# Local attention layers: the shifted input of a step in two buffers, in a loop body of two steps

**Profiler page.** The page is one execution under the profiler, slowest core; times in us unless marked ns, Lnnn a source line. Parts: engine busy times, 40 slices in busy tenths (PEclk is TensorE's granted clock), DMA queues, the critical chain, the costliest instruction groups (busy, mean ns, idle before and its releaser), DMA issues. The chain is left out here.

```text
span 1200.4 us, 45155 instructions
## 1 busy us (share of the span) xinstructions
PE 1089.2 (91%) x17811; PEld 875.6 (73%) x17822; DVE 912.8 (76%) x2068; ACT 828.1 (69%) x2261; POOL 606.3 (51%) x541
## 2 busy tenths in 40 slices
PE   7676999986899999999999999999999999999975
PEld 3553555554778888888888888888888888888843
DVE  4865877764888878888888888888888888888822
ACT  2116888763667777777787777778777777877753
POOL 3314644442555655556656556555556655545620
PEclk9788999998999999999999999999999999999985
DMA  3002000002433444335434344344443444334300
GB/s 98 1 1 98 2 1 0 0 0 67 112 99 102 125 120 114 99 103 136 114 100 116 108 135 118 87 112 129 127 106 99 106 129 125 105 101 109 96 24 17
DMA packets 159340, 103.23 MB, mean 86 GB/s; under 512 B 14080, under 2 KB 157568, under 8 KB 159296
## 3 DMA queue, kind: packets, MB, share of 16 engines
q1 hardware_dynamic: 159296, 102.64, 31.8%
HBM read 70.49 MB, written 25.82 MB: 80 GB/s over the span
## 5 line engine op out<-in xcount | busy, mean ns | idle before, releaser
L1234 POOL TENSOR_TENSOR la_qk<-la_qk,la_rn 128x512 f32<-128x512 f32 x192 | 200.1, 1042 | 262.6 <-ACT la_rn L1307 261.0
L1224 POOL TENSOR_TENSOR la_qk<-la_t 128x512 f32<-128x512 f32 x192 | 245.1, 1276 | 101.6 <-DVE la_t L1182 101.6
L1049 PE MATMUL psum<-la_Wqkv,la_xs 128*128 128x256 f32 x768 | 203.8, 388 | 35.0 <-DMA la_xs<-Z 23.4
L1181 DVE TENSOR_TENSOR la_t<-psum,la_tab 128x512 f32<-128x512 f32 x192 | 132.6, 690 | 82.6 <-PE psum L1049 80.3
L1049 PEld LDWEIGHTS psum<-la_Wqkv,la_xs 128*128 128x128 f32 x768 | 141.4, 190 | 64.9 <-issue 34.7
L1256 ACT COPY la_V<-psum 128x256 f32<-128x256 f32 x192 | 71.0, 370 | 114.5 <-PE psum L1054 113.9
L1190 DVE TENSOR_REDUCE la_sf<-la_sq 128x8 f32<-128x512 f32 x192 | 130.2, 678 | 15.1 <-ACT la_sq L1278 15.1
L1278 ACT ACTIVATE la_sq<-psum 128x512 f32<-128x512 f32 x192 | 114.1, 594 | 34.9 <-DVE la_t L1182 25.7
L1182 DVE TENSOR_TENSOR la_t<-psum,la_tab 128x512 f32<-128x512 f32 x192 | 130.7, 681 | 0.0
L1054 PEld LDWEIGHTS psum<-la_Wqkv,la_xs 128*128 128x128 f32 x768 | 117.4, 193 | 10.3
L1054 PE MATMUL psum<-la_Wqkv,la_xs 128*128 128x128 f32 x768 | 118.2, 277 | 0.0
(11 more groups left out here) (195 smaller groups left out, 2353.4 us busy)
## 6 DMA issues: line engine op xcount, KB each, us to landing
la_VW<-la_VD SPq DMA_DIRECT2D x384, 128.0 KB, 2.8
la_VD<-la_V SPq DMA_DIRECT2D x96, 256.0 KB, 2.1
la_Wqkv<-in_la_wqkv SPq DMA_DIRECT2D x48, 192.0 KB, 2.9
la_Wo<-in_la_wo SPq DMA_DIRECT2D x48, 64.0 KB, 2.4
la_W<-in_la_w SPq DMA_DIRECT2D x6, 341.0 KB, 3.2
la_xs<-Z SPq DMA_DIRECT2D x24, 64.0 KB, 1.9
la_xf<-Z SPq DMA_DIRECT2D x24, 64.0 KB
la_xs<-Z SPq DMA_DIRECT2D x24, 63.8 KB, 2.1
```

Of the source, the lines that this page charges most:

```text
L1049: o = nc.tensor.matmul(ps[0][:, i * 2 * P:(i + 1) * 2 * P], xs[:, i * P:(i + 1) * P], Wqkv[:, p, 0:2 * P], start=True, stop=True)
L1181: nc.vector.tensor_tensor(t1[a][:, :], ps[0][:, :], tab[:, bass.ds(j // B * 2 * HALF, HALF)], ALU.mult).then_inc(s["t1"], 1)
L1224: nc.gpsimd.tensor_tensor(swap(qk[p % 4]), swap(t1[a]), swap(t2[a])[:, :, ::-1, :], ALU.add).then_inc(s["rot"], 1)
L1234: nc.gpsimd.tensor_tensor(heads(qk[p % 4][:, :]), heads(qk[p % 4][:, :]), bc(rn[a][:, :], LD), ALU.mult).then_inc(s["qk"], 1)
```

**Timings so far.**

| what | value |
|---|---|
| time, median of 3 runs | 1195.89 us (1193.72 to 1202.44) |
| profiled execution, its time / its span | 1202.21 us / 1200.4 us |
| TensorE matmul busy, over the span | 1089.2 us (91%) |
| VectorE / ScalarE / GpSimd busy | 912.8 / 828.1 / 606.3 us |
| 392 to 1108 us (20 steps): TensorE busy, granted clock | 695.08 of 716.00 us, 1.00 |
| TensorE's idle time ahead of the projections (L1049), ended by the xs transfer | 23.4 us |
| xs transfer, median from issue to landing | 1.9 us (lower half), 2.1 us (upper half) |
| instruction packets, queue 8 / queue 14, over the span | 28 (0.46 MB) / 16 (0.13 MB) |
| instruction packets from 430 to 1100 us | 1 |

**Reference program.**

```python
for i in range(6):
    x = attn_layer(shift_tokens(x), Wqkv[i], q_scale[i], k_scale[i], Wo[i]) + x   # 16 heads of 64, windows of 32
    x = ffn_layer(shift_tokens(x), ln_g[i], ln_b[i], W1[i], b1[i], W2[i], b2[i]) + x
```

**Change tried.** xs becomes two buffers, used by even and odd steps in turn. SyncE no longer waits for the last value projection (`vps`) before it fetches the next step's xs; it waits for x2 of step j-3, from the fourth step on. In the first step it waits for X itself. The loop's body becomes two steps, so that the buffer's number is fixed in the code, and the fourth step is written out ahead of the loop.

```diff
-    xs = sb("xs", [P, T])
+    xs = [sb(f"xs{i}", [P, T]) for i in range(2)]
...
     def run(eng, slot):
-        for j in range(3):
+        for j in range(4):
             for p in range(PAIRS):
-                slot(j, p, lambda d: PAIRS * j + p >= d, j >= 1, j >= 2, False)
-        with eng.Fori(3, STEPS) as j:
-            for p in range(PAIRS):
-                slot(j, p, lambda d: True, True, True, True)
+                slot(j, j % 2, p, lambda d: PAIRS * j + p >= d, j >= 1, j >= 2, j >= 3)
+        with eng.Fori(2, STEPS // 2) as two:
+            for e in range(2):
+                for p in range(PAIRS):
+                    slot(2 * two + e, e, p, lambda d: True, True, True, True)
...
-        def step(j, c, after, first=False):
+        def step(j, c, after, first=False, fed=True):
             for n in range(GROUPS):
                 if n == 3:
                     if not first:
                         sp.wait_ge(s["x1"], j)
                         shifted(xf, (c - 1) % B, s["xf_in"])
-                    sp.wait_ge(s["vps"], PAIRS * j + PAIRS)
-                    shifted(xs, (c + 1) % B, s["xs_in"])
+                    if first:
+                        sp.wait_ge(s["x0"], 1)
+                    if fed:
+                        sp.wait_ge(s["x2"], j - 2)
+                    shifted(xs[(c + 1) % 2], (c + 1) % B, s["xs_in"])
                 values(j, n)
                 after(n)
...
         for j in range(B - 1):
-            step(j, j, nothing, first=(j == 0))
+            step(j, j, nothing, first=(j == 0), fed=False)
...
-        def slot(j, p, live, front, mid, late):
+        def slot(j, e, p, live, front, mid, late):
...
-                    o = nc.tensor.matmul(ps[0][:, i * 2 * P:(i + 1) * 2 * P], xs[:, i * P:(i + 1) * P], Wqkv[:, p, 0:2 * P], start=True, stop=True)
+                    o = nc.tensor.matmul(ps[0][:, i * 2 * P:(i + 1) * 2 * P], xs[e][:, i * P:(i + 1) * P], Wqkv[:, p, 0:2 * P], start=True, stop=True)
```

More of the change, by code:

```diff
@@ L928, in run @@
     def run(eng, slot):
-        for j in range(3):
+        for j in range(4):
             for p in range(PAIRS):
-                slot(j, p, lambda d: PAIRS * j + p >= d, j >= 1, j >= 2, False)
-        with eng.Fori(3, STEPS) as j:
-            for p in range(PAIRS):
-                slot(j, p, lambda d: True, True, True, True)
+                slot(j, j % 2, p, lambda d: PAIRS * j + p >= d, j >= 1, j >= 2, j >= 3)
[3 more added lines that the diff above has]
+                    slot(2 * two + e, e, p, lambda d: True, True, True, True)
         for p in range(PAIRS):
-            slot(STEPS, p, lambda d: p < d, True, True, True)
+            slot(STEPS, 0, p, lambda d: p < d, True, True, True)
         for p in range(PAIRS):
-            slot(STEPS + 1, p, lambda d: False, False, True, True)
+            slot(STEPS + 1, 1, p, lambda d: False, False, True, True)
         for p in range(PAIRS):
-            slot(STEPS + 2, p, lambda d: False, False, False, True)
+            slot(STEPS + 2, 0, p, lambda d: False, False, False, True)
     @block.sync
@@ L1053, in slot @@
                 for i in range(TILES):
-                    o = nc.tensor.matmul(ps[1][:, i * P:(i + 1) * P], xs[:, i * P:(i + 1) * P], Wqkv[:, p, 2 * P:3 * P], start=True, stop=True)
+                    o = nc.tensor.matmul(ps[1][:, i * P:(i + 1) * P], xs[e][:, i * P:(i + 1) * P], Wqkv[:, p, 2 * P:3 * P], start=True, stop=True)
                 o.then_inc(s["vps"], 1)
@@ L1153, in _ @@
         dve.wait_ge(la["tabs"], 4 * DEPTH)
-        nc.vector.memset(xs[64:P, 0:1], 0.0)
+        for a in xs:
+            nc.vector.memset(a[64:P, 0:1], 0.0)
         nc.vector.memset(xf[64:P, 0:1], 0.0)
@@ L1157, in _, with slot @@
             nc.vector.memset(a[:, :, 1], 1e-24)
-        nc.vector.tensor_scalar(xs[0:64, :], X[0:64, 0:T], 1.0, None, ALU.mult).then_inc(s["xs0"], 1)
-        nc.vector.tensor_scalar(xs[64:P, 1:T], X[64:P, 0:T - 1], 1.0, None, ALU.mult).then_inc(s["xs0"], 1)
-        def slot(j, p, live, front, mid, late):
+        nc.vector.tensor_scalar(xs[0][0:64, :], X[0:64, 0:T], 1.0, None, ALU.mult).then_inc(s["xs0"], 1)
+        nc.vector.tensor_scalar(xs[0][64:P, 1:T], X[64:P, 0:T - 1], 1.0, None, ALU.mult).then_inc(s["xs0"], 1)
+        def slot(j, e, p, live, front, mid, late):
             k = PAIRS * j + p
```

**After the run.** Slower: a run takes 3.1% more time than it did.

The changed kernel takes 1239.26 us in the median of 4 runs (1228.07 to 1246.96) against 1197.12 us of the kernel before in the same session: 1.031 times as long, 95% interval 1.027 to 1.036. The ratio leaves out the run of 1246.96 us, which fell in a slower state of the chip. The profiled execution took 1228.07 us, with a span of 1226.3 us. First, from the page of the changed kernel: span, busy time, instruction queues, the first projections (L1056, which was L1049) and the xs transfers.

A forecast was written before the change was run, and what follows sets the result against it. TensorE was taken to set the pace in the local layers, at 35.8 us a step. Gains of 2.8 us in step 0 and 20 x 0.05 us at loop turns, 3.8 us in sum, took 1195.9 to 1192 us, between 1184 and 1206.

The forecast's parts named there:

- xs, the shifted input of the attention, goes out at best 0.1 us earlier: SyncE, steady local-layer steps: xs still stands behind the x1 wait and two xf issues, so goes out at best 0.1 us earlier.
- xs lands as before: TensorE, ahead of a step's first projection: xs lands near 710.3 as before, and the idle 0.75 us stay.
- A turn of the loop falls into the 0.75 us: TensorE, loop turns, 9 in place of 20: hidden in the wait for xs, so little gain, 20 x 0.05 us.
- Without a wait for x1 in step 0: SyncE, step 0: xs can go at 309.84 and not 312.21, 2.4 us earlier; gain put at 2.8 us.
- The other side: Loop body twice as long may be fetched again in 10 passes, about 2 us each: 1212 us; slower by over 1%: 0.17.

**Why the prediction was wrong.**

The prediction was 1192 us, between 1184 and 1206, with 69% for "within 1%"; measured were 1239.26 us, 3.1% slower. **The main cause: TensorE's loop body of two steps no longer stays on the chip.** Its instructions, 13 packets of 16 KB, are fetched again in each pass: 116 instruction packets against 1 between 430 and 1100 us. With the doubled body on TensorE alone, one buffer and the old wait, the kernel took 1245.06 us; with the doubled bodies on the three other engines alone, 1197.59 us. With fewer and larger matmuls (on wrong windows), which shorten TensorE's program to an estimated 112 KB for two steps, no such packet came between 500 and 1030 us and the body of two steps took as long as that of one (ratios to the kernel before 1.0291 and 1.0285). The length of the body costs the time, and not the two steps in it.

The Trainium skill, "Runtime: NRT & Kernel Launch", section "Instruction fetch mechanics", states 128 KiB of instruction memory for TensorE, filled in blocks of 16 KiB. The traces agree: packets of 16 KB, a body of 13 of them fetched anew, one of some 112 KB not, one of 160 KB again. The section also states that a taken branch stalls when its target is not in the current window of two pages. The stall at each turn of the long body agrees; the window of two pages does not: the body of one step, half of 13 packets or 104 KB, turned without a packet. Here the measurement decides.

Point by point:

- *xs, the shifted input of the attention, goes out at best 0.1 us earlier, since its issue stands behind the wait for x1 (attention added to X) and the two issues of xf, the other shifted input.* Right. xs follows xf by 1.24 us in both kernels. The wait that the change takes away was never the last one in a steady step; the second buffer is bought and not used. When xs was moved ahead of the wait for x1, its wait did vanish, and the changed kernel took 1215.38 in place of 1239.26 us.
- *xs lands as before, and TensorE's idle time of 0.75 us ahead of each step stays.* Wrong. The idle time ahead of a step grew to 1.6 to 2.9 us, and the landing from 2.1 to 3.2 us in the median. xs is spread over the DMA engines and has landed when the last has. At one boundary nearly all of it had moved by 751 us, while a trickle of one packet at a time went on to 752.4, from the end of an instruction packet of 1.65 us on. The late xs is all of the loss at the boundary inside the body, 1.1 us in the mean: there the wait vanished with an earlier xs although the instruction packets stayed. That these packets are what made it late is argued from their times: in each of the 18 steps one started 2.5 to 3.2 us ahead of the boundary.
- *A turn of the loop falls into the 0.75 us in which TensorE waits anyway, so 9 turns in place of 20 bring little.* **This is the step that failed.** It took the turn's cost of the short body for the long one: the sum put 20 x 0.05 = 1 us of gain (no row stands behind the 0.05) and nothing for fetching the body again. A turn to instructions that are still held hid in 0.75 us; a turn to instructions that must be fetched stops TensorE for 2.6 to 3.4 us even when xs has long landed (27.7 us in nine turns), and a further 0.5 to 0.8 us some 3 us later at eight of the nine turns of the changed kernel. The 18 steps behind the first five took 35.2 us more.
- *Without a wait for x1 in step 0, xs goes out earlier there and saves 2.8 us.* The wait went, the size isn't shown. In the changed kernel xs ended no wait ahead of step 1, and steps 0 and 1 together went from 64.0 to 60.0 us, steps 0 to 4 from 173.4 to 168.4. But two kernels that keep the old wait there, with the doubled body on TensorE alone and on the other engines alone, took 60.6 and 60.7 us for steps 0 and 1, and 169.6 and 171.3 us for steps 0 to 4. Against these the gain is 0.6 to 0.8 us, or 1.2 to 2.9 us; the rest is a difference between executions. In the profiled execution of before, an instruction packet of 1.62 us came while that xs was under way.
- *The other side: a body too long to be kept, fetched again in 10 passes at about 2 us, 1212 us.* The right mechanism, with a chance of 17% and too low a price. 10 fetches at 2 us left out the late xs at the inner boundaries, the second stall behind a turn, and TensorE's clock, which fell after some of the longer waits. Over the 18 steps the granted clock was 1.00 in the kernel before with 626.5 us of TensorE busy, 0.99 in the changed kernel with 631.3, and 0.97 with the doubled body on TensorE alone with 647.0. Further runs of the changed kernel with a mean granted clock of 0.958 and 0.963 took 1238 and 1240 us, the profiled one with 0.971 took 1228. So the clock is the likely place of the rest of the 42 us between the medians; the trace of such a run isn't on record.

The profile of before held the warning. Its first steps are written out, so their instructions are fetched as they run, and there the boundaries looked as those of the changed kernel do throughout. The boundaries in TensorE's timeline of the kernel before:

```profile
350.44 1.13 PE L1049 MATMUL psum<-la_Wqkv,la_xs 128*128 128x256 f32 x4 [2.59 <-DMA la_xs<-Z]
387.36 1.12 PE L1049 MATMUL psum<-la_Wqkv,la_xs 128*128 128x256 f32 x4 [2.46 <-DMA la_xs<-Z]
424.09 1.12 PE L1049 MATMUL psum<-la_Wqkv,la_xs 128*128 128x256 f32 x4 [1.70 <-DMA la_xs<-Z]
459.86 1.13 PE L1049 MATMUL psum<-la_Wqkv,la_xs 128*128 128x256 f32 x4 [0.74 <-DMA la_xs<-Z]
```

While packets arrived (15 of them from 286 to 392 us, 5 more until 430 us) the idle time was 1.7 to 2.6 us; after the first pass, when they had stopped, it was 0.74 us. A fetch beside a step had a price in rows of that profile, 1 to 1.9 us a boundary over the 0.74, and the prediction's other side counted one stall in each pass, where two boundaries pay. The body's length could be read there as well. 28 packets of 16 KB in the whole kernel and none in the later passes say that one step is kept. The 20 steps of the kernel before:

```profile
392.00:1108.00 716.00, 695.08 (x13877) 602.70 (x13876) 593.97 (x1398) 551.53 (x1319) 415.72 (x360) 1.00 0.43 114
```

13,877 matmuls and 13,876 weight loads in 20 steps are 1,388 instructions of TensorE a step, and a doubled body has 2,776 before its waits are counted. The same section of the Trainium skill gives room for 2,048 instructions on TensorE; the 116 packets agree.

**What to carry to other kernels.**

Before unrolling a loop, look at the instruction queues in the DMA view: if packets stop after the first pass, the body is kept, and a longer one may not be. The price is then not only a stall at each turn: short transfers that someone waits for land later while the fetches go on (3.2 us in place of 2.1 here). And a looser wait helps only if it was the last one: here the instructions ahead of it in the same queue had hidden it already.

**What the runs showed of the hardware.**

- Instruction packets are 16 KB each and take 0.9 to 1.9 us. In the steps in which they came, a transfer of 64 KB took 3.2 us to land in place of 2.1.
- TensorE's loop body was kept at an estimated 104 and 112 KB, and was fetched again in full in every pass at 160 KB (10 packets) and at 208 KB (13 packets).
- A wait can have two causes that end together. At the turns the profile named the xs transfer (2.5 us in the mean); with xs early some 3 us came up as "issue". Only the run told them apart.
- After a longer wait the granted clock can fall from full speed (2.4 GHz) to half (1.2 GHz). With xs early it fell behind all nine turns, after waits of 2.6 to 3.4 us (0.51 to 0.57 in the 3.5 to 7 us from there); in the changed kernel behind two of the 18 boundaries, after 1.87 and 2.35 us, but not after 2.87; why there isn't known. In the changed kernel the wait of 2.35 us ahead of 942.56 was followed by a projection of 2.07 us in place of 1.13. Its windows before, at and after (busy times, granted clock, DMA share, GB/s):

```profile
903.80:942.50 38.70, 36.18 (x694) 31.19 (x694) 29.92 (x70) 28.09 (x67) 21.19 (x19) 0.96 0.35 94
942.50:947.00 4.50, 4.44 (x78) 3.72 (x79) 1.63 (x3) 1.34 (x3) 0.80 (x2) 0.62 0.45 124
947.00:980.80 33.80, 31.95 (x618) 27.64 (x617) 28.20 (x68) 25.75 (x64) 19.33 (x18) 1.00 0.39 104
```

- Sixteen score matmuls of 32 output rows were faster than four of 128 rows. The timeline of the kernel before with its score and output matmuls made four of 128 rows each:

```profile
602.48 0.66 PE L1076 MATMUL psum<-la_qkT 64*128 64x64 f32 x8
602.97 0.61 PE L1084 MATMUL psum<-la_VW,la_OP 64*128 64x65 f32 x8
603.51 0.33 PE L1093 MATMUL psum<-identity,la_qk 128*128 128x128 f32 x1
```

The eight records of the large scores take 602.97 - 602.48 = 0.49 us; the 32 records of the small ones took 0.27 us in the kernel before (707.43 to 707.70). The difference, 0.22 us in each of 8 slots, is 1.8 us a step, close to the 1.5 us by which a step of this kernel was longer (37.3 against 35.8 us, with 0.25 us less of waiting for xs).
